# Layer 1's attention as one pipeline over eight tiles, and the gates mapped inside the mixture's first tile

**Profile.** How to read it: one execution, slowest core, us unless ns; L and a number is a source line. 1 busy time by engine, 2 the same in 40 slices (tenths; PEclk the granted TensorE clock), 3 DMA queues, 4 the chain that set the end, 5 groups by cost and what they waited for, 6 DMA issues and landing times. The chain is left out here.

```text
span 1933.1 us, 39046 instructions
## 1 busy us (share of the span) xinstructions
PE 1757.6 (91%) x15004; PEld 1352.0 (70%) x15005; DVE 958.6 (50%) x1535; ACT 630.3 (33%) x1309; POOL 514.0 (27%) x398
## 2 busy tenths in 40 slices
PE   7999999999968999599999958586899999999996
PEld 5777777777746777478888723234788888888885
DVE  2444444444446766546467025456534783847800
ACT  2333333333322111155554412121333333333332
POOL 1111111111003100055555400001234443444432
PEclk9999999999978998599999958796899999999998
DMA  7311110111012000456668267233435663645612
GB/s 246 94 45 33 43 42 23 43 43 43 1 47 80 14 14 14 139 157 180 159 167 262 55 224 262 87 109 134 166 76 141 173 196 98 195 141 173 174 22 60
DMA packets 113768, 211.46 MB, mean 109 GB/s; under 512 B 8873, under 2 KB 29993, under 8 KB 113649
## 3 DMA queue, kind: packets, MB, share of 16 engines
q1 hardware_dynamic: 103376, 186.10, 29.3%
q0 software_dynamic: 10304, 24.12, 7.1%
HBM read 188.89 MB, written 23.40 MB: 110 GB/s over the span
## 5 line engine op out<-in xcount | busy, mean ns | idle before, releaser
L1526 POOL TENSOR_TENSOR x_hl<-rows,x_hh 128x512 fp32r<-128x512 f32 x138 | 191.7, 1389 | 262.3 <-ACT x_hh L1570 261.5
L1650 PE MATMUL x_YP<-x_w2l,x_hh 128*128 128x512 f32 x552 | 229.1, 415 | 6.3 <-DVE x_w2l L1479 5.7
L1628 PE MATMUL x_HP<-x_w1l,x_xh 128*128 128x512 f32 x552 | 221.5, 401 | 3.9 <-ACT x_xh L1549 3.9
L1477 DVE CAST x_w1h<-x_stage 128x1024 fp32r<-128x1024 f32 x96 | 107.7, 1122 | 229.1 <-PE x_HP L1633 226.5
L1651 PE MATMUL x_YP<-x_w2h,x_hh 128*128 128x512 f32 x552 | 217.9, 395 | 0.0
L1629 PE MATMUL x_HP<-x_w1h,x_xh 128*128 128x512 f32 x552 | 217.2, 393 | 0.0
L1555 ACT ACTIVATE rows<-x_HP 128x512 f32<-128x512 f32 x138 | 82.7, 599 | 370.7 <-PE x_HP L1633 370.6
L308 POOL TENSOR_TENSOR c_ctxl<-c_raw,c_ctxh 128x1024 fp32r<-128x1024 f32 x30 | 71.3, 2377 | 388.7 <-ACT c_ctxh L464 388.7
L1633 PE MATMUL x_HP<-x_w1h,x_xl 128*128 128x512 f32 x552 | 149.4, 393 | 0.0
L1654 PE MATMUL x_YP<-x_w2h,x_hl 128*128 128x512 f32 x552 | 149.1, 392 | 0.0
L486 ACT ACTIVATE c_sm<-c_sm,c_nmax 128x257 f32<-128x257 f32 x128 | 64.1, 503 | 209.4 <-DVE c_nmax L415 209.4
(11 more groups left out here) (315 smaller groups left out, 3253.5 us busy)
## 6 DMA issues: line engine op xcount, KB each, us to landing
x_stage<-in_w SPq DMA_DIRECT2D x192, 512.0 KB, 4.2
l_ctxT<-in_ctxT SPq DMA_DIRECT2D x32, 516.0 KB, 7.8
c_raw<-in_ctxT SPq DMA_DIRECT2D x32, 512.0 KB, 4.0
l_ctxn<-in_ctx SPq DMA_DIRECT2D x32, 512.0 KB, 6.5
c_maskt<-in_mask SPq DMA_DIRECT2D x8, 514.0 KB, 4.5
rows_out<-rows SPq DMA_DIRECT2D x16, 256.0 KB, 2.0
sums<-x SPq DMA_DIRECT2D x2, 2048.0 KB, 12.4
x<-in_x SPq DMA_DIRECT2D x1, 2048.0 KB, 13.7
```

The costliest lines, as they stand in the source:

```text
L1477: dve.tensor_copy(high, stage[:, q % RING])
L1526: pool.tensor_tensor(hl[:, 4 * c:4 * c + 4, :].rearrange("p k n -> p (k n)"), g[c % 2], hh[:, 4 * c:4 * c + 4, :].rearrange("p k n -> p (k ...
L1628: pe.matmul(HP[:, c % 2, :], xh[:, k, :], w1l[:, k, cols], start=(k == 0), stop=False)
L1650: pe.matmul(YP[:, 0, :], hh[:, k, :], w2l[:, k, :], start=(k == 0), stop=False)
```

**Old kernel.**

| what | us |
|---|---|
| device time, median of three runs | 1932.63 (1932.52 to 1937.11) |
| the profiled execution's own time | 1934.92 |
| its span in the profile | 1933.1 |
| TensorE busy | 1757.6 (91%) |
| VectorE, ScalarE, GpSimd busy | 958.6, 630.3, 514.0 |
| layer 1's attention: its first instruction, first load of mixture 1 | 1132.5, 1330.6 |
| mixture 1: first load, first expert product | 1330.6, 1352.0 |

**Reference program.**

```python
# x: (32, 32, 512); ctx: (32, 257, 512); E = 8 experts, top 2
x = x + _L0_xattn_ref(_layernorm(x), ctx, ctx, mask, ...)
x = x + _L0_attn_ref(_layernorm(x), qkv_weights)
x = x + _L0_ffn_ref(_layernorm(x), ...)             # latent attention, router, mixture 0 (hidden 1024, biases)
x = x + _L1_xattn_ref(_layernorm(x), ctx, ctx)      # softmax over features of (x ctx^T / sqrt(512)) ctx
x = x + _L1_attn_ref(_layernorm(x), Wq, Wk, Wv, Wo) # 2 heads of 128, one k and v, rotary, causal
x = x + _L1_ffn_ref(_layernorm(x), router_w, w1, w2) # mixture 1 (hidden 2048): sum over top-2 of gate * w2 gelu(w1 x)
```

**Patch.** Layer 1: the loop and its slots go. Every engine now runs through "periods", in each of which it does its steps for up to five tiles in a fixed order (the lag says how many tiles back); every product has a set bank out of eight; buffers are single or double, contexts have three (transposed) and four; the router's products are part of the period. The softmax of the heads takes its shift and its sums in ScalarE's exponentials. Mixture: the first product of one-hot matrices tells rows only (24 columns instead of 70); the gates get a second product of 46 columns inside the first tile; ScalarE casts the first four weight pieces; the high part of the rows is taken from PSUM and not from the copy in SBUF. The core of the diff:

```diff
-            dve.tensor_copy(gate_part[0][:], core.gate[:])
-            dve.tensor_scalar(told[:, :, 3 * ST:TOLD], core.gate[:].rearrange("p t k -> p (t k)").unsqueeze(2), 0.0, None, ALU.mult)
...
-            dve.tensor_tensor(told[:, :, 0:ST], tile_hot, row_part[:].unsqueeze(2).to_broadcast([P, 2 * T, ST]), ALU.mult)
-            for c, part in enumerate(gate_part):
-                dve.tensor_tensor(told[:, :, ST * (c + 1):ST * (c + 2)].rearrange("p (k t) m -> p k t m", k=2),
-                                  tile_hot.rearrange("p (k t) m -> p k t m", k=2),
-                                  part[:].bitcast(F32).rearrange("p t k -> p k t").unsqueeze(3).to_broadcast([P, 2, T, ST]), ALU.mult)
+            dve.tensor_tensor(row_told[:, :, 0:ST], tile_hot, row_part[:].unsqueeze(2).to_broadcast([P, 2 * T, ST]), ALU.mult)
...
-            dve.tensor_copy(core.gate_of[:], RP[:, 1, ST:2 * ST])
-            dve.drain()
-            dve.tensor_tensor(core.gate_of[:], core.gate_of[:], RP[:, 1, 2 * ST:3 * ST], ALU.add).then_inc(gates_known, 1)
...
+            dve.drain()
+            for c, part in enumerate(gate_part):
+                op = dve.tensor_tensor(gate_told[:, :, ST * c:ST * c + ST].rearrange("p (k t) m -> p k t m", k=2),
+                                       tile_hot.rearrange("p (k t) m -> p k t m", k=2),
+                                       part[:].bitcast(F32).rearrange("p t k -> p k t").unsqueeze(3).to_broadcast([P, 2, T, ST]), ALU.mult)
+            op.then_inc(gates_told, 1)
...
+                    if first and q < RING:
+                        dve.wait_ge(first_high, q + 1)
+                    else:
+                        dve.tensor_copy(high, stage[:, q % RING])
+                        dve.drain()
...
+            dve.wait_ge(gates_made, 1)
+            dve.tensor_copy(core.gate_of[:], RP[:, 1, 0:ST])
+            dve.drain()
+            dve.tensor_tensor(core.gate_of[:], core.gate_of[:], RP[:, 1, ST:2 * ST], ALU.add).then_inc(gates_known, 1)
...
+            for q in range(RING):
+                is_w1, c, k = piece(q)
+                act.wait_ge(piece_in[q], 16)
+                act.activation(w1h[:, k:k + 2, 512 * c:512 * c + 512], stage[:, q], ACT.Copy).then_inc(first_high, 1)
...
+            def gates():
+                pe.wait_ge(gates_told, 1)
+                for i in range(2 * T):
+                    op = pe.matmul(RP[:, 1, 0:2 * ST], lane_hot[:, i, :], gate_told[:, i, :], start=(i == 0), stop=(i == 2 * T - 1))
+                op.then_inc(gates_made, 1)
+
             def middle(m, c, e):
+                if isinstance(m, int) and m == 0 and c == 0:
+                    gates()
...
-        GROUPS = ((0,), (1,), (2, 3))
...
+        FAR_T, FAR_N = 3, 4
...
+        BANK = {"LS": 0, "XT1": 1, "PTT": 2, "LT": 3, "XT0": 4, "QKV": 6, "ROWST": 5, "PV": 2, "LO": 7, "OT": 1,
+                "RT": 3, "LG": 5, "SC": 4, "WO": 6}
+        ORDER = (("LS", 0), ("XT1", 1), ("PTT", 2), ("LT", 0), ("XT0", -1), ("QKV", 1), ("ROWST", 3), ("PV", 2), ("LO", 0),
+                 ("OT", 2), ("RT", 1), ("LG", 3), ("SC", 1), ("WO", 2))
+        PERIODS = range(-1, T + 3)
...
+            load_ctxn(0)
+            load_ctxn(1)
+            load_ctxT(2)
+            load_ctxn(2)
+            load_ctxn(3)
             for t in range(T):
-                sp.wait_ge(rows_made[t % SL], t // SL + 1)
+                if t + FAR_T < T:
+                    wait_made(sp, "LS", t)
+                    load_ctxT(t + FAR_T)
+                if t + FAR_N < T:
+                    wait_made(sp, "LO", t)
+                    load_ctxn(t + FAR_N)
...
+            norm0(0)
+            for j in PERIODS:
+                if is_tile(j - 3):
+                    add_output(j - 3)
+                if is_tile(j):
+                    last_score(j)
+                if is_tile(j - 3):
+                    normed(2, j - 3, core.rows[:, j - 3, :])
+                if is_tile(j + 2):
+                    norm0(j + 2)
+                if is_tile(j - 1):
+                    rotate(j - 1)
+                if is_tile(j - 2):
+                    heads(j - 2)
+                if is_tile(j):
+                    feature_softmax(j)
+                if is_tile(j - 3):
+                    logits(j - 3)
+                if is_tile(j - 1):
+                    softmax(j - 1)
+                if is_tile(j):
+                    normed(1, j, xn[1][:])
...
+            for j in PERIODS:
+                if is_tile(j):
+                    scores(j)
+                if is_tile(j - 1):
+                    copy("XT1", j - 1, flat(xT[1][:]), D)
+                if is_tile(j - 2):
+                    copy("PTT", j - 2, flat(pT[:]), 2 * P)
+                if is_tile(j):
+                    scores_T(j)
+                if is_tile(j + 1):
+                    copy("XT0", j + 1, flat(xT[0][:]), D)
+                if is_tile(j - 3):
+                    copy("ROWST", j - 3, flat(rowsT[:]), D)
+                if is_tile(j):
+                    feature_exp(j)
+                if is_tile(j - 2):
+                    copy("OT", j - 2, flat(oT[:]), 2 * P)
+                if is_tile(j - 1):
+                    copy("RT", j - 1, flat(rT[:]), W3)
+                    exps(j - 1)
...
+            for j in PERIODS:
+                if is_tile(j):
+                    scores(j)
+                if is_tile(j - 1):
+                    x_T(1, j - 1)
+                if is_tile(j - 2):
+                    exps_T(j - 2)
+                if is_tile(j):
+                    scores_T(j)
+                if is_tile(j + 1):
+                    x_T(0, j + 1)
+                if is_tile(j - 1):
+                    qkv(j - 1)
+                if is_tile(j - 3):
+                    rows_T(j - 3)
+                if is_tile(j - 2):
+                    sums(j - 2)
+                if is_tile(j):
+                    linear(j)
+                if is_tile(j - 2):
+                    heads_T(j - 2)
+                if is_tile(j - 1):
+                    rotated_T(j - 1)
+                if is_tile(j - 3):
+                    logits(j - 3)
+                if is_tile(j - 1):
+                    head_scores(j - 1)
+                if is_tile(j - 2):
+                    out(j - 2)
...
```

More of the change, by code:

```diff
@@ L105, in passes @@
     return pe.matmul(out, x_high, w_high, start=False, stop=last)
[L108 to L115, removed]
 class Core:
@@ L1574, in end @@
                     wait_count(act, y_added, 16 * m)
+                    if isinstance(m, int) and m == 0:
+                        act.wait_ge(gates_known, 1)
                     act.wait_ge(y_part, NC * m + 2 * NC)
@@ new lines, in phase_layer1 @@
+        flat = lambda a: a.rearrange("p k n -> p (k n)")
+        wqkv, wo, rw, ctxl = inputs.wqkv, inputs.wo, inputs.rw, inputs.ctxl
+        third = sb("ctxT2", [P, NB, K, SKP])
+        ctxT = [inputs.ctxT[:, 0], inputs.ctxT[:, 1], third[:]]
+        ctxn = [sb(f"ctxn{n}", [P, NB, 2, D]) for n in range(FAR_N)]
+        mhalf = sb("mhalf", [P, 1])
+        stats, mv, veps, rstd = ([sb(f"{a}{n}", [P, w]) for n in range(3)] for a, w in (("stats", 6), ("mv", 2), ("veps", 1), ("rstd", 1)))
+        xn, xT = [sb(f"xn{n}", [P, D]) for n in range(2)], [sb(f"xT{n}", [P, K, P]) for n in range(2)]
@@ new lines, in phase_layer1 @@
+        ls, lsl, lT = sb("ls", [P, SK]), sb("lsl", [P, 32]), sb("lT", [P, 3, P])
+        fm, fs, fi, ex = sb("fm", [P, 1]), sb("fs", [P, 1]), sb("fi", [P, 1]), sb("ex", [P, D])
+        t1, t2, r = sb("t1", [P, W3]), sb("t2", [P, W3]), sb("r", [P, W3])
+        v = [sb(f"v{n}", [P, HS]) for n in range(2)]
+        rT, sm, pT = sb("rT", [P, 3, P]), sb("sm", [P, 2, P]), sb("pT", [P, 2, P])
+        nm, rs, ri = sb("nm", [P, 2]), sb("rs", [P, 2]), sb("ri", [P, 2])
+        o, oT, rowsT = sb("o", [P, 2, HS]), sb("oT", [P, 2, P]), sb("rowsT", [P, K, P])
@@ L1719, in phase_layer1 @@
         lg, lmax, lsum, linv = sb("lg", [P, T, E]), sb("lmax", [P, T]), sb("lsum", [P, T]), sb("linv", [P, T])
-        R = [ctx.enter_context(nc.psum_tensor(f"l1_R{s}", [P, 512], F32)) for s in range(SL)]
-        LS = ctx.enter_context(nc.psum_tensor("l1_LS", [P, SL, 512], F32))
-        weights_in, ctxT_in = inputs.weights_in, inputs.ctxT_in
+        R = ctx.enter_context(nc.psum_tensor("l1_R", [P, 8, 512], F32))
+        weights_in = inputs.weights_in
         WEIGHTS = 16 * 4
-        ctxn_in = [[sem(f"ctxn_in{e}{b}") for b in range(NB)] for e in range(2)]
@@ L1736, in phase_layer1 @@
-        rows_stored = sem("rows_stored")
-        XT0, LT, LO, XT1, QKV, RT, SC, PTT, PV, OT, WO = range(11)
-        USES = 11
-        GROUPS = ((0,), (1,), (2, 3))
+        ctxT_in, ctxn_in = [sem(f"ctxT_in{t}") for t in range(T)], [sem(f"ctxn_in{t}") for t in range(T)]
+        mhalf_set, rows_stored = sem("mhalf_set"), sem("rows_stored")
+        var_ready, rstd_ready, xn_ready = ([sem(f"{a}{n}") for n in range(3)] for a in ("var_ready", "rstd_ready", "xn_ready"))
```

(319 more changed lines are left out.)

221 lines of the change are left out of this document (41 added, 180 removed).

**Estimate beforehand.** Layer 1 was taken as bound by latency, with no engine full. About 169 us in place of 198 there (29 us less) and 3 us less in the mixtures gave 1901 us, range 1887 to 1919.

**Effect.** Change in run time: -2.2%.

The changed kernel takes 1890.93 us (median of four runs, 1888.17 to 1893.69) against 1934.28 us of the kernel before: 43.4 us less, ratio 0.9775 (95% interval 0.9753 to 0.9796).

| stage, us of the profile | before | after | two halves | two buffers | VectorE casts | mixture alone |
|---|---|---|---|---|---|---|
| up to mixture 0 (code unchanged) | 795.7 | 792.2 | 792.6 | 790.9 | 793.7 | 790.7 |
| mixture 0 | 336.8 | 336.1 | 338.4 | 335.6 | 339.3 | 335.3 |
| layer 1's attention | 198.1 | 165.8 | 189.7 | 163.2 | 162.9 | 198.5 |
| mixture 1 | 602.5 | 596.3 | 595.4 | 596.0 | 601.7 | 596.1 |
| span | 1933.1 | 1890.3 | 1916.0 | 1885.7 | 1897.6 | 1920.6 |

The account below looks back on a forecast made before the run.

Parts of the forecast that it names:

- Layer 1 is bound by latency, and one pipeline over eight tiles takes 29 us off it: Layer 1's attention: no engine is full, TensorE waits for chains and transfers; about 169 us in place of 198.
- The sum of layer 1: Layer 1: six full periods 102 us, filling some 33, draining about 29, clock below full 5; about 169 us.
- The period of 17 us: Layer 1: TensorE's work per tile, about 15 us at full clock, plus an exposed chain priced at 2 us.
- the exposed chain: Layer 1, behind each period's feature product: reduction, exponential and two ScalarE copies before the head scores; priced at 2 us.
- The forecast's slower case: Layer 1: single buffers make every period wait for tile chains on both sides; 25 us a period, kernel about 1946 us.
- I count 1 to 2 us per mixture, 3 us together: Start of each mixture: 1.0 us of gate products leaves the row map's path, ScalarE takes four VectorE casts (0.7 us each).

Follow-up runs that it names:

- two halves: Changed kernel with layer 1's pipeline run over tiles 0 to 3, emptied, and started again for tiles 4 to 7; 1912.06 us, ratio 0.9899.
- two buffers: Changed kernel with two context buffers of each kind, as before, in place of three and four; 1885.80 us, ratio 0.9760.
- VectorE casts: Changed kernel with VectorE, not ScalarE, again casting the first four weight pieces of each mixture; 1895.92 us, ratio 0.9812.
- mixture alone: Kernel before with the changed mixtures and the old layer 1; 1926.30 us, ratio 0.9977.

**Why the prediction was right in kind and short by 12 us.**

The forecast was 1901 us (1887 to 1919), 31.6 us less than the 1932.63 us then known; 1890.93 us lies inside, and 43.4 us were gained. Of the 12 us that were missed, 3.4 are layer 1, 3.9 the mixtures, and 3.5 a stage in which nothing was changed.

*Layer 1 is bound by latency, and one pipeline over eight tiles takes 29 us off it: right.* It lost 32.4 us (198.1 to 165.8 in the profiles). The main cause of the whole outcome is that the pipeline fills and empties once instead of twice: with the changed kernel made to empty after four tiles and start again, 23.9 of the 32.4 us were back and the kernel took 1912.06 us. Of the 23.9, 15.4 us were idle time of TensorE and 8.5 us the same products at a lower clock (0.83 against 0.86), so the low clock did stretch the work, as the forecast said. It priced the new layer as a sum and did not name the second filling as what would be saved. By the timelines another 4.1 us come from the router, of which one tile and not eight is left at the end, and some 3 to 4 from the order within four tiles; neither was tested by a run of its own.

*The sum of layer 1 (fill 33, six periods 102, drain 29, clock 5; 169 us): right in total, partly by luck.* Measured are 29.3, 101.4 and 35.1 us: filling was 4 us shorter, draining 6 us longer, and the six periods with their low clock 6 us shorter than the 107 forecast for them. The period of 17 us came out at 15.7 to 17.5 us, made up otherwise: TensorE's work of 15 us at full clock was 14.6, the exposed chain leaves it idle 1.1 us, not 2, and the rest is half clock in some of the periods. The forecast's slower case (25 us a period) comes to 1949 us by the same sum, not 1946.

*Transfers were named among what layer 1 waits for, with contexts loaded further ahead as part of the cure: wrong in weight.* With two context buffers of each kind, as before, the changed kernel took 1885.80 us. In the old layer 1 no engine's wait is put down to a transfer either; TensorE's largest, in the waits view, is for VectorE's norms, ahead of the transposes of the normalized rows:

```profile
PE l_R L1954 <- DVE l_xn L1816: 37.7, 12, 7.7
```

So the old layer's 158 GB/s fit a layer that waited for other engines; more buffers in the old kernel were not tried.

*"I count 1 to 2 us per mixture, 3 us together": this is the step that was mis-sized.* Mixture 1 alone gained 6.2 us. The forecast priced four casts at 0.7 us each and then counted less than their sum. VectorE paces the first tile up to the first product with w2, so the casts taken from it come off a wait: 5.7 us before, 0.7 after, and 4.3 again with the casts given back to VectorE, where mixture 1 lost 5.4 of its 6.2 us: 3.6 are the wait, the rest mostly a spell of half clock behind it. The casts are slower on ScalarE (1.06 us against 0.69) and still pay, since ScalarE is idle there and does them while VectorE still sorts. The Trainium skill, page Perfetto Trace Analysis, section Optimizing Scalar/DVE Operations, says that such work may be moved to ScalarE when VectorE is saturated; this trace agrees: in the ten microseconds around that wait (1362 to 1372 us of the kernel before) VectorE was busy 9.6. The shorter row map brought no more than 1.2 us to the first product (20.2 us after the stage's start, 21.4 before), because 16 products of 24 columns take as long as 16 of 70 (3.59 and 3.63 us). In mixture 0 TensorE has no wait for a split ahead of w2 in either kernel, and its 0.7 us are within the spread of the profiles.

*Not forecast: 3.5 us in code that is the same.* In both kernels TensorE stands still at about 683 us, with no releaser in the profile, in TensorE's timeline of the kernel before and of the changed one:

```profile
683.63 0.43 PE L1112 MATMUL s_SC<-s_lkT,s_lqT 32*32 32x32 f32 x26 [1.54 <-issue]
```

```profile
684.25 0.43 PE L1056 MATMUL s_SC<-s_lkT,s_lqT 32*32 32x32 f32 x26 [1.33 <-issue]
```

Behind the 1.54 us the clock fell to 0.53 for the 7 us from 684, behind the 1.33 us it stayed at 1.00. Seven microseconds at 0.53 cost some 3.3 us (an estimate), nearly the whole difference. Across the six profiles this stage takes 790.7 to 795.7 us. Nothing in the traces ties that share of the 43.4 us to the change; it is most likely chance of the runs, which is not shown, as only one profile of the kernel before was taken.

**What to carry to other kernels.**

Before pricing the inside of a pipeline, count how often it fills and empties: over eight tiles, emptying once more after four cost 24 us of layer 1's 190, more than all else that was reordered. Before deepening buffers, look for a wait for a transfer: here the trace showed none, and the deeper buffers brought nothing; low bandwidth can be the sign of a wait elsewhere. Work that is moved off an engine counts where another engine waits for it, even if it goes to a slower engine that idles: in mixture 1 four casts of 0.69 us took 3.6 us off such a wait, and in mixture 0, where there was none, no gain could be seen.

**What the runs showed of the hardware.**

A steady pipeline with one gap of 1.1 us in each period (1.9 us in the first) did not keep the full clock: the first four of the six periods run at 0.89 to 0.93, the last two have the same gap and run at 1.00. The fourth and the fifth hold the same 102 products and take 17.4 and 15.7 us; transfers do not part them, at 16 and 18 GB/s. With two context buffers the third period took 15.7 us and the fifth 17.4, where the changed kernel has 17.5 and 15.7; the lines open its third to sixth period:

```profile
1189.85 1.95 PE L1965 MATMUL l_R<-l_ctxT,l_xT 128*32 128x257 f32 x32
1205.52 1.96 PE L1965 MATMUL l_R<-l_ctxT,l_xT 128*32 128x257 f32 x32
1222.89 1.95 PE L1965 MATMUL l_R<-l_ctxT,l_xT 128*32 128x257 f32 x32
1240.24 1.96 PE L1965 MATMUL l_R<-l_ctxT,l_xT 128*32 128x257 f32 x32
```

Layer 1 as a whole took 165.8, 163.2 and 162.9 us in three profiles, at mean clocks of 0.86, 0.88 and 0.88. The Trainium skill, page Perfetto Trace Analysis, section Matmul Optimizations, asks for products back to back because the engine's power follows its use; the rows agree in that the clock is lowest where TensorE idles most (0.68 while the pipeline drains, busy 22 of 35 us; 0.93 in the six periods, busy 93 of 101), and add that the effect of one short gap varies from period to period. What decides it is not shown. A hundred microseconds of unchanged code ahead of mixture 0, in the windows view before and after, differ the same way:

```profile
640.00:740.00 100.00, 95.71 (x2538) 79.14 (x2536) 69.98 (x145) 18.41 (x33) 9.51 (x12) 0.97 0.05 16
```

```profile
640.00:740.00 100.00, 95.90 (x2676) 79.62 (x2675) 71.69 (x148) 18.91 (x34) 11.40 (x14) 1.00 0.05 17
```
